# Depthwise convolution: values kept in SBUF, bands loaded as one run a partition, column tiles in turn

### What does this kernel compute?

```python
xn = _ln(xf, norm1_g, norm1_b)                       # in windows of 8x8
q, k, v = (qkv[0] * SCALE, qkv[1], qkv[2])
attn = softmax(einsum('whnd,whmd->whnm', q, k) + bias)
out = einsum('whnm,whmd->whnd', attn, v)
...
v6 = v.reshape(B, nw, nw, NH, WS, WS, hd)
img = v6.transpose(0, 4, 1, 5, 2, 3, 6).reshape(B, H, W, C)
img = conv_general_dilated(img, gaze_w, (1, 1), ((4, 4), (4, 4)),
        dimension_numbers=('NHWC', 'HWIO', 'NHWC'), feature_group_count=C) + gaze_b
...
out = (out + gz) @ proj_w.T + proj_b
xf = shortcut + out;  xf = xf + mlp(_ln(xf, norm2_g, norm2_b))
```

### Which lines change?

The values stay in SBUF: the window part stores a tile's values with eight DMAs into v_sb, where a partition is an image row of one batch. The convolution splits them by channel straight from there, ScalarE for batch 0 and VectorE for batch 1, each in two copies, one for each half of the partitions. The padding is zeroed once in v_ch. The taps are laid out in DRAM so that the 40 bands of a group, 68 floats apart, form one run of 2720 floats a partition, loaded with two DMAs. The loop over kt becomes the innermost one. The tensor gz is allocated after the window part. The order of the value channels is the plain one.

```diff
...
-QC = P // 4
 GE = (GK + 1) // 2
 BANDS = 4
-LINE = 128
+PITCH = H + GK // 2
+LINES = KT * 4 * GE
+RUN = LINES * PITCH
...
 def load_band(engine, taps, band, band_landed, n, s):
-    for kt in range(KT):
-        for half in range(2):
-            line = taps[bass.ds(kt * P + n * 4, 1), half, 0:1]
-            src = bass.AP(tensor=line.tensor, offset=line.offset, ap=[[1, H], [2 * LINE, 4 * GE], [1, H]])
-            engine.dma_start(band[64 * half:64 * half + 64, s, kt].rearrange("p c e h -> p (c e) h"),
-                             src).then_inc(band_landed[s], 16)
-
-
-def window_part(nc, x1, qkvw, bv, rpb, vec, ident, v_img, o_att, taps, band, band_landed):
+    for half in range(2):
+        run = taps[bass.ds(n, 1), half, 0:1]
+        engine.dma_start(band[64 * half:64 * half + 64, s],
+                         bass.AP(tensor=run.tensor, offset=run.offset, ap=[[1, H], [1, RUN]])).then_inc(
+                             band_landed[s], 16)
+
+
+def window_part(nc, x1, qkvw, bv, rpb, vec, ident, v_sb, o_att, taps, band, band_landed):
     with ExitStack() as ctx:
         def sb(name, shape, dt=F32):
...
                 sp.dma_start(x_in[:, k], x1[b].rearrange("(k p) n -> p k n", p=P)[
                     :, :, bass.ts(i, CHUNK)]).then_inc(x_landed[k], 16)
-            def store(b, i, k):
-
-                sp.wait_ge(vt_ready, (b * CHUNKS + i) * 2 + 4)
-                rows = v_img[b].rearrange("q (r i) (s c) n -> i c r s q n", i=WS, c=WS)[bass.ds(i, 1)]
+            def store(n):
+
+                b, i = divmod(n, CHUNKS)
+                sp.wait_ge(vt_ready, n * 2 + 4)
                 for c in range(W // WS):
-                    half = slice(64 * (c % 2), 64 * (c % 2) + 64)
-                    for q in range(4):
-                        sp.dma_start(rows[0, c, :, :, q], vt[half, k, c // 2, 64 * q:64 * q + 64]).then_inc(
-                            v_stored[k], 16)
-
-            def pair(b, i, following):
-
-                for k in range(2):
-                    if following:
-                        sp.wait_ge(centered, b * CHUNKS + 2 * i + k + 2)
-                        load(following[0], 2 * following[1] + k, k)
-                    store(b, 2 * i + k, k)
+                    sp.dma_start(v_sb[64 * b + i:64 * b + 64:WS, c::WS], vt[64 * (c % 2):64 * (c % 2) + 64, n % 2, c // 2]
+                                 ).then_inc(v_stored[n % 2], 16)
+
             load(0, 0, 0)
             load(0, 1, 1)
-
             for s in range(BANDS):
                 load_band(sp, taps, band, band_landed, s, s)
-            for b in range(B):
-                with sp.Fori(0, CHUNKS // 2 - 1) as i:
-                    pair(b, i, (b, i + 1))
-                pair(b, CHUNKS // 2 - 1, (b + 1, 0) if b + 1 < B else None)
+            for n in range(TILES):
+                if n + 2 < TILES:
+                    sp.wait_ge(centered, n + 2)
+                    load((n + 2) // CHUNKS, (n + 2) % CHUNKS, n % 2)
+                store(n)
...
             denominators(TILES - 1, 3)
-def conv_part(nc, v_img, taps, band, band_landed, gz):
+def conv_part(nc, v_sb, taps, band, band_landed, gz):
     with ExitStack() as ctx:
-        def sb(name, shape, dt=F32):
-            return ctx.enter_context(nc.sbuf_tensor("conv_" + name, shape, dt))
-
         def sem(name):
             return ctx.enter_context(nc.semaphore("conv_" + name))
-        v_sb = sb("v_sb", [P, 2, B, PADW, 2 * QC])
-        v_ch = sb("v_ch", [P, 2, KT, 4, B, PADW])
+
+        v_ch = ctx.enter_context(nc.sbuf_tensor("conv_v_ch", [P, 2, KT, 4, B, PADW], F32))
...
+        GROUPS8 = P // 4
+
+        def channels(b, n):
+
+            return v_sb[64 * b:64 * b + 64].rearrange("p w (k c) -> p k c w", k=KT)[:, :, bass.ds(4 * n, 4)]
+
+        def apart(half, s, b):
+            at = GK // 2 - half
+            return v_ch[64 * half:64 * half + 64, s, :, :, b, at:at + W]
         block = ctx.enter_context(nc.Block())
...
             for s, n in ((convolved, BANDS), (gz_copied, 2)):
                 pool.sem_inc(s, n)
-
-            for k in range(2):
-                for b in range(B):
-                    for n, cols in enumerate((slice(0, GK // 2), slice(W + GK // 2 - 1, PADW))):
-                        if k or b or n:
-                            pool.wait_ge(padding_done, 2 * (B * k + b) + n)
-                        nc.gpsimd.memset(v_sb[:, k, b, cols], 0.0).then_inc(padding_done, 1)
+            nc.gpsimd.memset(v_ch[:], 0.0).then_inc(padding_done, 1)
         @block.scalar
         def _(act):
-            def load(q):
-
-                for b in range(B):
+            act.wait_ge(padding_done, 1)
+            with act.Fori(0, GROUPS8 // 2) as j:
+                for s in range(2):
+                    act.wait_ge(convolved, 2 * j + s + BANDS - 1)
                     for half in range(2):
-                        at = GK // 2 - half
-                        act.dma_start(v_sb[64 * half:64 * half + 64, q % 2, b, at:at + W],
-                                      v_img[b, q]).then_inc(v_landed[q % 2], 16)
-            act.wait_ge(padding_done, 2 * B)
-            load(0)
-            act.wait_ge(padding_done, 4 * B)
-            load(1)
-            for q in range(4):
-                act.wait_ge(v_landed[q % 2], 64 * (q // 2 + 1))
-                with act.Fori(0, PERQ // 2) as j:
-                    for s in range(2):
-                        act.wait_ge(convolved, q * PERQ + 2 * j + s + BANDS - 1)
-                        for kt in range(KT):
-                            src = v_sb[:, q % 2, :, :, kt * QC:(kt + 1) * QC].rearrange("p b w c -> p c (b w)")
-                            last = nc.scalar.activation(v_ch[:, s, kt].rearrange("p c b w -> p c (b w)"),
-                                                        src[:, bass.ds(8 * j + 4 * s, 4)], ACT.Identity)
-                        last.then_inc(v_split, 1)
-                if q + 2 < 4:
-                    act.wait_ge(v_split, (q + 1) * PERQ)
-                    load(q + 2)
+                        last = nc.scalar.activation(apart(half, s, 0), channels(0, 2 * j + s), ACT.Identity)
+                    last.then_inc(split_first, 1)
         @block.tensor
         def _(pe):
             with pe.Fori(0, GROUPS8 // BANDS) as t:
                 for s in range(BANDS):
                     n = t * BANDS + s
-                    pe.wait_ge(band_landed[s], 64 * t + 64)
-                    pe.wait_ge(v_split, n + 1)
+                    pe.wait_ge(band_landed[s], 32 * t + 32)
+                    pe.wait_ge(split_first, n + 1)
+                    pe.wait_ge(split_second, n + 1)
                     pe.wait_ge(gz_copied, n + 1)
                     pe.sem_inc(convolving, 1)
                     for c in range(4):
-                        for kt in range(KT):
-                            for e in range(GE):
+                        for e in range(GE):
+                            for kt in range(KT):
+                                line = (kt * 4 + c) * GE + e
                                 last = nc.tensor.matmul(conv[s % 2][64 * kt:64 * kt + 64, c],
-                                                        band[:, s, kt, c, e], v_ch[:, s % 2, kt, c, :, 2 * e:2 * e + W],
+                                                        band[:, s, line * PITCH:line * PITCH + H],
+                                                        v_ch[:, s % 2, kt, c, :, 2 * e:2 * e + W],
                                                         start=e == 0, stop=e == GE - 1)
                     last.then_inc(convolved, 1)
         @block.vector
         def _(dve):
-            with dve.Fori(0, GROUPS8 // 2) as j:
+            def split(n, s):
+                dve.wait_ge(convolved, n + BANDS - 1)
+                for half in range(2):
+                    last = nc.vector.tensor_copy(apart(half, s, 1), channels(1, n))
+                last.then_inc(split_second, 1)
+
+            def collect(n, s):
+                dve.wait_ge(convolved, n + 1 + BANDS)
+                nc.vector.tensor_copy(gz[:, bass.ds(4 * n, 4)], conv[s][:]).then_inc(gz_copied, 1)
+
+            dve.wait_ge(padding_done, 1)
+            split(0, 0)
+            split(1, 1)
+            with dve.Fori(0, GROUPS8 // 2 - 1) as j:
                 for s in range(2):
-                    dve.wait_ge(convolved, 2 * j + s + 1 + BANDS)
-                    nc.vector.tensor_copy(gz[:, bass.ds(8 * j + 4 * s, 4)], conv[s][:]).then_inc(gz_copied, 1)
+                    collect(2 * j + s, s)
+                    split(2 * j + 2 + s, s)
+            for s in range(2):
+                collect(GROUPS8 - 2 + s, s)
 def turn_part(nc, gz, o_att, flip, osum, mlp_loads, mlp_weights_landed):
...
 def program(nc, x, wqk, bqk, wg, wout, vec, ident, qkvw, bv, rpb, projw, taps, flip, fc1w, fc2w, out):
     x1 = nc.dram_tensor("x1_scratch", (B, C, PIX), F32).ap()
     nonlocal_part(nc, x, wqk, bqk, wg, wout, vec, ident, x1)
```

(54 more changed lines are left out.)

### What does the profiler show before the change?

One profiled execution on the slowest core, in us unless ns is written; L12 is line 12 of the kernel. 1 busy time (PEld: TensorE's weight loads), 2 busy tenths in 40 slices (PEclk: granted clock), 3 DMA queues, 4 the chain that ended last, 5 costly groups with the idle time before them and its releaser, 6 DMA issues. The chain is left out here.

```text
span 3655.2 us, 86177 instructions
## 1 busy us (share of the span) xinstructions
PE 3428.5 (94%) x30810; PEld 2187.6 (60%) x31168; DVE 2272.2 (62%) x2919; ACT 1771.5 (48%) x3078; POOL 2130.6 (58%) x2383
## 2 busy tenths in 40 slices
PE   6999999999998899999999997899995697999999
PEld 4566666666665466666666665566665696444444
DVE  6787878878775888788887884677660014222221
ACT  6555555555556555555555554455542230333332
POOL 5899999999997699999999997232230000000000
PEclk9999999999999999999999998999997799999999
DMA  2000000000001000000000001311219993010110
GB/s 69 2 13 6 11 6 6 11 6 11 6 8 39 10 7 11 6 6 11 6 11 6 6 13 49 86 52 54 65 44 194 205 194 136 23 35 23 35 34 17
DMA packets 251318, 140.08 MB, mean 38 GB/s; under 512 B 206016, under 2 KB 225088, under 8 KB 250176
## 3 DMA queue, kind: packets, MB, share of 16 engines
q1 hardware_dynamic: 244448, 112.66, 13.1%
q10 hardware_dynamic: 6752, 25.91, 2.9%
HBM read 104.97 MB, written 33.55 MB: 38 GB/s over the span
## 5 line engine op out<-in xcount | busy, mean ns | idle before, releaser
L430 POOL TENSOR_TENSOR p_low<-probs 128x384 bf16<-128x384 f32 x2048 | 1865.0, 933 | 199.6 <-ACT probs L340 116.5
L340 ACT ACTIVATE probs<-sT 128x512 f32<-128x512 f32 x2048 | 1112.0, 595 | 900.8 <-PE sT L197 900.0
L487 DVE TENSOR_REDUCE chunk_max<-s_max 128x1 f32<-128x1024 f32 x960 | 1174.2, 1223 | 376.3 <-PE s_max L187 370.2
L210 PE MATMUL acc<-g_sb,probs 128*128 128x129 bf16 x8192 | 861.8, 221 | 5.0 <-POOL p_low L430 4.4
L212 PE MATMUL acc<-g_sb,p_low 128*128 128x65 bf16 x8192 | 832.5, 193 | 0.0
L210 PEld LDWEIGHTS acc<-g_sb,probs 128*128 128x128 bf16 x8192 | 739.0, 98 | 132.0 <-POOL p_low L430 13.3
L212 PEld LDWEIGHTS acc<-g_sb,p_low 128*128 128x128 bf16 x8192 | 728.7, 98 | 120.2 <-issue 0.3
L197 PE MATMUL sT<-q,kl 128*128 (+1 forms) x2048 | 777.6, 380 | 19.1 <-issue 0.4
L196 PE MATMUL sT<-q,kh 128*128 (+1 forms) x1698 | 645.9, 380 | 0.2 <-ACT q L346 0.2
L187 PE MATMUL s_max<-kh,q 128*128 128x512 bf16 x1920 | 574.7, 381 | 6.7 <-DVE chunk_max L487 6.5
L493 DVE TENSOR_TENSOR p_low<-probs 128x256 bf16<-128x256 f32 x1024 | 527.5, 515 | 61.9 <-ACT probs L340 61.7
(11 more groups left out here) (107 smaller groups left out, 3007.1 us busy)
## 6 DMA issues: line engine op xcount, KB each, us to landing
band<-in_taps SPq DMA_DIRECT2D x128, 320.0 KB, 6.0
conv_v_sb<-v_scratch ACTq DMA_DIRECT2D x16, 1024.0 KB, 18.0
x_ring<-in_x SPq DMA_DIRECT2D x16, 512.0 KB, 3.7
x_res<-in_x SPq DMA_DIRECT2D x32, 256.0 KB, 2.8
x_scratch<-y SPq DMA_DIRECT2D x32, 256.0 KB, 2.2
window_x_in<-x_scratch SPq DMA_DIRECT2D x16, 512.0 KB, 3.8
v_scratch<-window_vt SPq DMA_DIRECT2D x512, 16.0 KB
o_scratch<-window_o_sb ACTq DMA_DIRECT2D x16, 512.0 KB, 3.0
```

Source lines behind the costliest of these rows:

```text
L210: nc.tensor.matmul(out, p_high[:, u % 4, cols], g_sb[:, 2 * u + k, :], start=u == 0 and k == 0 and t % 2 == 0, stop=False, skip_group_chec ...
L340: nc.scalar.activation(probs[:, u % 4, k * GROUP:(k + 1) * GROUP], sT[:, SCORE_BANK[j]], ACT.Exp).then_inc(exped, 1)
L430: last = nc.gpsimd.tensor_tensor(p_low[:, u % 4, cols], probs[:, u % 4, cols], p_high[:, u % 4, cols], ALU.subtract)
L487: nc.vector.tensor_reduce(chunk_max[:, p:p + 1], s_max[:].rearrange("p h n -> p (h n)"), X, ALU.max).then_inc(pair_free, 1)
```

### How fast was the old version?

| what | value |
|---|---|
| time, median of 3 runs (range) | 3656.95 us (3648.59 to 3663.03) |
| profiled execution: own time / span | 3657.04 us / 3655.2 us |
| busy: PE, PE weight loads, VectorE, ScalarE, GpSimd | 94%, 60%, 62%, 48%, 58% |
| convolution, first to last matmul start | 2775.0 to 3017.9 us |
| conv matmuls: instructions, busy | 2560, 200.4 us |
| band loads: DMAs, size of each | 128, 320 KB |
| value loads: DMAs, size of each | 16, 1024 KB |

### What was expected?

The convolution was to be set by 147 us of matmuls, with bands at 108 us, taken as 155 us with hand-overs and late bands. Sum: 3657 - 23 - 88 - 5 = 3541 us, 3512 to 3595 in 8 cases of 10.

### Faster or slower?

New time over old: 0.9711, so faster.

The changed kernel takes 3548.38 us, the median of four runs (3544.64 to 3550.22), against 3652.77 us for the kernel before, measured in the same rounds. The ratio is 0.9711, with a 95% interval of 0.9684 to 0.9738. The profiled execution has a span of 3542.6 us. It is the fastest of the four, so the two traces differ by 112.6 us and the medians by 104.4.

A forecast was written before the change was run, and what follows sets the result against it.

The forecast's parts named there:

- The start of the convolution: Between window attention and first conv matmul: values in SBUF need no load, so 12 of 35 us stay, a gain of 23.
- The convolution itself: First to last conv matmul: 243 us fall to 155 us, hand-overs and some late bands included, a gain of 88.
- the price of the band transfers: Band loads in the convolution: 39 MB take 108 us at 362 GB/s, 199 us if they stay at 196.
- the bands at 196 GB/s: In the convolution, matmuls staying at 78 ns or bands at 196 GB/s shrink the gain to some 72 us, 3585 us.
- slow case: Convolution: 64 partitions reading the same 11 KB drop transfers to 110 GB/s, bands take 355 us, kernel near 3735; slower 0.03.
- The matmuls: In the convolution, two column tiles in turn should give some 57 ns a matmul instead of 78: 147 us.
- The splits on ScalarE and VectorE: In the convolution, splits of 2.4 us a group on ScalarE, now shared with VectorE, fit under 4.6 us of matmuls.
- The window attention: In the window part, fewer stores should free the SyncE queue and give about 5 us.

### Why the prediction came out close, and which steps of it failed

The prediction was 3541 us, and the kernel took 3548.4 us. That the total is near is luck: two steps missed in opposite directions. The convolution gained 42 us less than forecast and the window attention 32 us more.

**The start of the convolution: right.** The forecast left 12 of 35 us between the window attention and the first conv matmul, a gain of 23. The trace shows 10.1 of 35.1 us, a gain of 25.0. What vanished is the reload of the values from DRAM.

**The convolution itself, forecast at 155 us: wrong, 196.6 us.** The step that failed is the price of the band transfers. The forecast put the 196 GB/s of before down to rows of 256 B, and took the 362 GB/s of the next stage for rows of 10,880 B, so that the 39 MB of bands would take 108 us and hide behind the matmuls. The long rows ran at 215 GB/s, 181 us for the same bytes, and the matrix engine waited for them. With aligned starts the rate was 215 GB/s, with rows that share no bytes 219 GB/s, and with one DMA over all 128 partitions instead of two over 64 it was 316 GB/s, with the convolution in 142.2 us and the kernel at 3492.7 us (a trial kernel, which reads other bytes than the convolution's bands).

A transfer to 64 partitions was slow before and after: 203 GB/s in rows of 256 B, 215 in rows of 10,880 B and 207 in rows of 16 KB, in which the values were loaded before. This last rate was in the trace of before and spoke against row length as the cause. The stage whose 362 GB/s was borrowed loads 128 partitions at a time.

The prediction had slow bands as its middle case, "the bands at 196 GB/s", with a gain of 72 us and 3585 us; the convolution came out near that case (196.6 us against 199 us of transfers), and the total below it by the 32 us of the window attention. Its slow case, transfers at 110 GB/s because 64 partitions read the same 11 KB, did not come: with rows that share nothing the rate was only 219 instead of 215 GB/s. By the prediction's own terms that case adds up to 3741 us and not 3735.

**The matmuls, forecast at 57 ns and 147 us with the two column tiles in turn: right, and nearly worthless here.** Their busy time was 147.3 us. Where no band was late, a group of 80 instructions took 5.70 us before (71 ns an instruction) and 4.37 us with the tiles in turn (54.6 ns). The 78 ns that the forecast read for before are the busy time of the stage divided by its instructions, and that holds groups with late bands (6.27 us busy) and matmuls behind the long pauses at the lower clock; the undisturbed pace was 71. But the kernel after is bound by 6.49 us of transfer a group: with the tiles one after the other again it took 3549.8 us instead of 3548.4.

**The splits on ScalarE and VectorE: right.** About 2.2 and 1.5 us a group, under the matmuls' 4.37.

**The window attention, forecast at 5 us: wrong, 37.4 us.** The prediction named the queue of SyncE, but did not count it: 32 stores, one every 0.82 us, are 26.2 us, more than the 25.28 us that a tile takes otherwise. The inputs came late, the matrix engine waited up to 2.7 us in a tile and 14.1 us in all, and its granted clock fell, in one stretch of 50 us to 0.88 on average and in the four matmuls behind the longest wait to 0.50, so that they took 3.78 us instead of 1.96. The 23 us beyond the waits go with the lower clock; no run separates the two. The loop of before, written out so that the same 32 stores to DRAM have fixed addresses, took 3616.8 us, and its window attention was as fast as that of the changed kernel: 391.8 us from the first store to the last matmul, against 429.2. The changed kernel has both, 8 stores and fixed addresses. Fixed addresses alone were enough; 8 stores at 0.82 us would be 6.6 us a tile, so fewer stores alone should be enough too, but that is an estimate and was not run.

**The main cause of the measured 104 us.** It is work taken off the DMA engines and off the queue that feeds them. First, SyncE's issue of the value stores no longer bounds the window attention: 37.4 us by the traces, and the experiment that changed this alone made the kernel 32 us faster (3616.8 us).

Second, the 16.8 MB of values are no longer loaded in a stage that the transfers bound. From the last matmul of the window attention to the last of the convolution it took 278.0 us before and 206.7 us after, a gain of 71.3 us. In the trace of before the values' loads stand in three places: the 35.1 us ahead of the first conv matmul, now 10.1 us, and two pauses in the convolution, when the third and fourth quarter were loaded through the same DMA engines as the bands and a group took 28.2 and 28.0 us instead of 5.7. The first place gave 25.0 us and the two pauses about 45. The bytes say the same: before, 28 x 128 x 10,240 B of bands and 16.8 MB of values are 53.5 MB; after, the bands alone are 39.0 MB, and the 14.5 MB that are gone are worth 71 us at the 205 GB/s of before.

The kernel before with fixed store addresses differs from the changed kernel mainly in this stretch, and it took 3616.8 us against 3548.4, so some 70 us belong to what was changed there. That nearly all of it is the values, and not the bands' new layout or the column order, is in part argued: the column order alone was worth about 1.5 us, but the values and the layout were not run apart. By the rates the bands in one run a partition gave about nothing, as the rate rose by 5% and the bytes by 6%.

### What carries over to other kernels?

Price a transfer by a row with the same set of partitions, not only with the same length of row: with DMAs over 64 partitions, one queue at a time, the DMA engines were fully busy at 203 to 219 GB/s, and one DMA over 128 partitions made the same loads at 316 GB/s or more. Where a queue issues many small DMAs in each pass of a loop, multiply their number by the length of one in the queue's own timeline and compare with the period of the pass; here fixed addresses alone brought one store every 0.82 us down to one every 0.61. A faster inner pace is worth only what the next limit lets through, so look for that limit's rate before you add the gain to the sum.

### What did the runs show of the hardware that was not expected?

- SyncE issued a store every 0.82 us where the address came from the loop's counter, and every 0.61 us where it was fixed (26.2 and 19.6 us for 32). The store itself took 0.62 and 0.57 us; in the loop two register instructions of 37 and 36 ns stood before each.
- Five matmul pairs on one 64-column tile and then five on the other already overlap in part: 71 ns an instruction of 128 columns in float32, and 54.6 ns in turn. The mlp's matmuls, without column tiles, took 460 ns for 512 columns, 115 ns for as many.
- DMAs from one queue over one half of the partitions each reached 215 GB/s, such DMAs in flight on two queues at once 236 GB/s together, and DMAs over both halves at least 316 GB/s. Rows of 256 B over one half still reached 203 GB/s.
- Behind a wait of 2.68 us for an input the granted clock was 0.50 while the next four matmuls ran, and over the stretch of 50 us that follows the wait 0.88. Where the inputs came in time it was 1.00 in these stretches.
